# Scans and second normalisations of the last two groups placed inside the first sequence of the layers

**Trace summary.** One profiled execution on the slowest core, in us unless ns is written; L12 is line 12 of the kernel. 1 busy time (PEld: TensorE's weight loads), 2 busy tenths in 40 slices (PEclk: granted clock), 3 DMA queues, 4 the chain that ended last, 5 costly groups with the idle time before them and its releaser, 6 DMA issues. The chain is left out here.

```text
span 2133.0 us, 64819 instructions
## 1 busy us (share of the span) xinstructions
PE 1997.7 (94%) x21611; PEld 1395.9 (65%) x21611; DVE 1524.2 (71%) x3500; ACT 1693.9 (79%) x4280; POOL 1468.1 (69%) x1678
## 2 busy tenths in 40 slices
PE   5799999999999999999999999999999998988696
PEld 2466666666666666666666666666666665655486
DVE  5677777777777777777777777777777764788654
ACT  4589898989898989898989898989898985655355
POOL 6787878787878787878787878787878762244343
PEclk8899999999999999999999999999999998999888
DMA  3232223222233222323222322223544243000023
GB/s 83 59 74 53 59 69 84 62 59 52 60 83 76 55 59 52 91 62 69 52 59 69 84 62 59 52 60 83 119 98 102 52 104 84 2 12 12 13 62 107
DMA packets 191396, 138.95 MB, mean 65 GB/s; under 512 B 47758, under 2 KB 183636, under 8 KB 191172
## 3 DMA queue, kind: packets, MB, share of 16 engines
q1 hardware_dynamic: 189028, 133.09, 26.2%
q0 software_dynamic: 2272, 4.72, 0.7%
HBM read 28.36 MB, written 14.96 MB: 20 GB/s over the span
## 5 line engine op out<-in xcount | busy, mean ns | idle before, releaser
L722 ACT ACTIVATE pr<-bank,mx 128x64 f32<-128x64 f32 x1536 | 336.9, 348 | 0.3 <-DVE mx L824 0.2
L911 POOL TENSOR_TENSOR qr<-t 128x512 f32<-128x512 f32 x192 | 245.8, 1280 | 126.2 <-DVE t L804 119.5
L803 DVE TENSOR_TENSOR t<-bank,rot_t 128x512 f32<-128x512 f32 x384 | 263.0, 685 | 96.1 <-PE bank L565 90.7
L899 POOL TENSOR_TENSOR qr<-qr,rn 128x512 f32<-128x512 f32 x192 | 200.6, 1045 | 174.5 <-DVE rn L775 174.5
L804 DVE TENSOR_TENSOR t<-bank,rot_t 128x512 f32<-128x512 f32 x384 | 261.6, 681 | 0.0
L914 POOL TENSOR_TENSOR kr<-t 128x512 f32<-128x512 f32 x192 | 245.8, 1280 | 0.0
L917 POOL TENSOR_TENSOR sqh<-sq 128x512 f32<-128x512 f32 x192 | 245.1, 1277 | 0.0
L684 ACT ACTIVATE sq<-bank 128x512 f32<-128x512 f32 x192 | 114.4, 596 | 156.5 <-DVE t L804 156.3
L730 ACT ACTIVATE kBD<-bank 64x512 f32<-64x512 f32 x384 | 229.1, 597 | 3.1 <-PE bank L522 0.8
L565 PE MATMUL bank<-wqkv,xs 128*128 128x512 f32 x384 | 208.6, 625 | 10.7 <-ACT sq L684 3.8
L616 PE MATMUL bank<-kBD,qT 128*32 128x128 f32 x6144 | 207.5, 276 | 0.4 <-ACT bank L669 0.3
(11 more groups left out here) (243 smaller groups left out, 4333.0 us busy)
## 6 DMA issues: line engine op xcount, KB each, us to landing
vBD<-vS SPq DMA_DIRECT2D x1152, 64.0 KB, 2.0
vBD<-vS SPq DMA_DIRECT2D x576, 32.0 KB, 1.8
wqkv<-in_L_ffn_Wqkv_dram SPq DMA_DIRECT2D x12, 768.0 KB, 6.5
rows<-const SPq DMA_DIRECT2D x4, 2244.0 KB, 11.2
wo<-in_L_ffn_Wo_dram SPq DMA_DIRECT2D x12, 256.0 KB, 2.9
t<-rows SPq DMA_DIRECT2D x39, 66.0 KB, 1.9
vBD<-in_L_ffn_W_dram SPq DMA_DIRECT2D x1, 2048.0 KB, 8.6
vBD<-in_L_ffn_W_dram SPq DMA_DIRECT2D x8, 256.0 KB, 7.1
```

What stands on the lines that cost most here:

```text
L722: ins = act.activation(pr[:, slot % 2, hd, :], bank[5][:, hd * 64:(hd + 1) * 64], ACT.Exp, bias=mx[:, slot % 2, hd:hd + 1])
L803: dve.tensor_tensor(t1[:, m], src, tab[:, 0, :].unsqueeze(1).broadcast_to([P, HH, DH]), ALU.mult)
L899: pool.tensor_tensor(x, x, rn[:, slot, half * HH:(half + 1) * HH].unsqueeze(2).broadcast_to([P, HH, DH]), ALU.mult).then_inc(norm.sem, 1)
L911: pool.tensor_tensor(qr[:, slot].rearrange("p (h d) -> p h d", d=DH), t1[:, 0], t2[:, 0], ALU.add).then_inc(q_add.sem, 1)
```

**Old kernel.**

| | value |
|---|---|
| time, median of 3 (range) | 2139.51 us (2134.79 to 2140.08) |
| profiled execution, its own time | 2134.76 us |
| its span | 2133.0 us |
| busy in the span: TensorE, VectorE, ScalarE, GpSimd | 94%, 71%, 79%, 69% |

**Computes.**

```python
x: (8, 256, 128)
x = x + L0_attn(norm(x), Wz, bz, Wh, bh):
    z_pre = x @ Wz + bz; h_tilde = x @ Wh + bh; z = sigmoid(z_pre)
    return parallel_scan(1.0 - z, z * h_tilde)
x = x + L0_ffn(norm(x), ...):
    for i in range(6):
        x = attn_layer(shift_tokens(x), Wqkv[i], q_scale[i], k_scale[i], Wo[i]) + x
        x = ffn_layer(shift_tokens(x), ln_g[i], ln_b[i], W1[i], b1[i], W2[i], b2[i]) + x
x = x + L1_attn(norm(x), ...)
x = x + L1_ffn(norm(x), ...)
```

**Patch.** VectorE takes over the products of the first normalisation, between the moments of the groups. The start handles the scans and second normalisations so that groups 0 and 1 are scanned, and group 0 is normalised into `uT`, before the first pair. Scan 2 stands in unit 0 of the first pair and scan 3 in unit 2 (on VectorE ahead of the unit's last reduction, `ss`); the second normalisations of groups 1, 2 and 3 follow in the units and at the head of the second pair. Groups 2 and 3 use PSUM banks and SBUF tiles that the first pair leaves free, turns go to bank 6 and turns back to bank 7. The seeding of the score bank, the Exp table and the swap of late weights move to the end of the first pair, and the two bfloat16 casts of the causal mask and the identity from the start to the head of the second attention. The Sigmoid table is loaded ahead of the zeroing of `kBD`.

```diff
-        zs, za = ([t1[:, i].rearrange("p h d -> p (h d)"), qr[:, i, :]] for i in range(2))
-        zb, hs = ([t2[:, i].rearrange("p h d -> p (h d)"), qr[:, 2 + i, :]] for i in range(2))
...
+        zs, za, zb, hs = [[], [], [], []]
+        for a, b in ((t1, t2), (None, None), (pr, ob), (pr, ob)):
+            pair = (qr[:, 0, :], qr[:, 1, :], qr[:, 2, :], qr[:, 3, :]) if a is None else (*halves_of(a), *halves_of(b))
+            for x, y in zip((zs, za, zb, hs), pair):
+                x.append(y)
...
+        xn1 = [late[:, 0:512], late[:, 512:1024]] + [x[:, :, :].rearrange("p c k -> p (c k)")[:, 0:512] for x in (gs, hT)]
...
+        def wide_back(pe, w, g):
+            pe.wait_ge(w_norm.sem, w_norm.after(NGR * w + g))
...
+        def wide_normalise(dve, w, g):
+            dve.wait_ge(w_rs.sem, w_rs.after(NGR * w + g))
+            for t in range(g * TG, (g + 1) * TG):
+                ins = dve.tensor_scalar(wnorm[:, t, 0:D], xtok[:, t, :], wmv[:, t, 0:1], wy[:, t:t + 1], ALU.subtract, ALU.mult)
+            ins.then_inc(w_norm.sem, 1)
+        zh_bank = ((bank[0], bank[1]), (bank[2], bank[3]), (bank[3], bank[4]), (bank[3], bank[4]))
+        src_bank = (bank[4], bank[5], bank[5], bank[5])
...
+        def source_pe(pe, g):
+            if g:
+                pe.wait_ge(ld_x[g].sem, 16)
+            if g >= 2:
+                pe.wait_ge(gru_res.sem, gru_res.after(g - 1))
+            for t in range(TG):
+                mm = pe.transpose(src_bank[g][:, t * P:(t + 1) * P], xtok[:, TG * g + t, :], ident)
...
+        def gates_pe(pe, g):
+            pe.wait_ge(w_out.sem, w_out.after(g))
+            if g >= 2:
+                pe.wait_ge(z_sig.sem, z_sig.after(g - 1, 1))
+                pe.wait_ge(gru_b.sem, gru_b.after(g - 1))
+                pe.wait_ge(gru_res.sem, gru_res.after(0))
+            for m in range(2):
+                mm = pe.matmul(zh_bank[g][m][:, :], wzh[:, m, :], xn1[g], start=True, stop=True)
+            mm.then_inc(zh_done.sem, 1)
...
+        def gru_pe(pe):
+            pe.wait_ge(ld_x[0].sem, 32)
+            wide_back(pe, 0, 0)
+            source_pe(pe, 0)
+            pe.wait_ge(ld_gru.sem, 16 * 4)
+            gates_pe(pe, 0)
+            wide_back(pe, 0, 1)
+            source_pe(pe, 1)
+            gates_pe(pe, 1)
+            wide_back(pe, 0, 2)
+            wide_turn(pe, 0)
+            wide_back(pe, 0, 3)
+            wide_turn(pe, 1)
+            gates_pe(pe, 2)
+            source_pe(pe, 2)
+            wide_back(pe, 1, 0)
+        def weave_pe(pe, i, j):
+            if not (isinstance(i, int) and i == 0):
+                return
+            if j == 0:
+                wide_back(pe, 1, 1)
+                wide_turn(pe, 2)
+                gates_pe(pe, 3)
+                source_pe(pe, 3)
+            if j == 2:
+                wide_back(pe, 1, 2)
+                wide_turn(pe, 3)
...
+        def gru_act(act):
+            act.wait_ge(ld_gru.sem, 16 * 4)
+            wide_out(act, 0, 0)
+            wide_out(act, 0, 1)
+            gates_act(act, 0)
+            wide_out(act, 0, 2)
+            gates_act(act, 1)
+            keep_act(act, 0)
+            wide_out(act, 0, 3)
+            keep_act(act, 1)
+            gates_act(act, 2)
+            wide_out(act, 1, 0)
+        def weave_act(act, i, j):
+            if not (isinstance(i, int) and i == 0):
+                return
+            if j == 0:
+                wide_out(act, 1, 1)
+                keep_act(act, 2)
+                gates_act(act, 3)
+            if j == 2:
+                wide_out(act, 1, 2)
+                keep_act(act, 3)
+        def gru_dve(dve):
+            wide_moments(dve, 0, 0)
+            wide_moments(dve, 0, 1)
+            wide_normalise(dve, 0, 0)
+            wide_moments(dve, 0, 2)
+            wide_normalise(dve, 0, 1)
+            wide_moments(dve, 0, 3)
+            wide_normalise(dve, 0, 2)
+            dve.wait_ge(ld_gru.sem, 16 * 4)
+            scan_dve(dve, 0)
+            wide_normalise(dve, 0, 3)
+            scan_dve(dve, 1)
+            wide_moments(dve, 1, 0)
+            wide_moments(dve, 1, 1)
+            wide_normalise(dve, 1, 0)
+            wide_normalise(dve, 1, 1)
+        def weave_dve(dve, i, j):
+            if not (isinstance(i, int) and i == 0):
+                return
+            if j == 0:
+                scan_dve(dve, 2)
+            if j == 1:
+                wide_moments(dve, 1, 2)
+            if j == 2:
+                wide_normalise(dve, 1, 2)
+                scan_dve(dve, 3)
+            if j == 3:
+                wide_moments(dve, 1, 3)
+            if j == UPB:
+                wide_normalise(dve, 1, 3)
+                swap_weights(dve)
...
+        def gru_pool(pool):
+            for g in range(NGR):
+                wide_rsqrt(pool, 0, g)
+            pool.memset(vBD[:, 1], 0.0).then_inc(zeroed.sem, 1)
+            pool.wait_ge(ld_const.sem, 16)
+            turn_tables(pool, 0)
+            wide_rsqrt(pool, 1, 0)
+            wide_rsqrt(pool, 1, 1)
+            pool.wait_ge(zeroed_k.sem, 2)
+            pool.wait_ge(w_out.sem, w_out.after(NGR))
+            shifted_copy(pool, xs, 0, xs_part, 0).then_inc(xs_in.sem, 1)
+        def weave_pool(pool, i, j):
+            if not (isinstance(i, int) and i == 0):
+                return
+            if j == 1:
+                wide_rsqrt(pool, 1, 2)
+            if j == 3:
+                wide_rsqrt(pool, 1, 3)
...
         def layers_pe(pe):
-            pe.matmul(bank[5][:, :], ident, cst("rot"), start=True, stop=True).then_inc(s_set.sem, 1)
             for i, j, live, has, unit in units(pe):
+                if isinstance(i, int) and (i, j) == (0, UPB):
+                    pe.wait_ge(gru_res.sem, gru_res.after(NGR - 1))
+                    pe.wait_ge(gru_b.sem, gru_b.after(NGR - 1))
+                    pe.wait_ge(z_sig.sem, z_sig.after(NGR - 1))
+                    pe.matmul(bank[5][:, :], ident, cst("rot"), start=True, stop=True).then_inc(s_set.sem, 1)
+                if isinstance(i, int) and (i, j) == (1, 0):
+                    wide_back(pe, 1, 3)
+                if isinstance(i, int) and (i, j) == (1, 1):
+                    pe.wait_ge(w_keep.sem, w_keep.after(NGR - 1))
+                    pe.wait_ge(w_out.sem, w_out.after(2 * NGR - 1))
                 if has(F_Q):
...
+                weave_pe(pe, i, j)
                 if has(F_T) and j == UPB:
                     turn_qk(pe, i, j, live, has, unit)
...
-            act.wait_ge(s_set.sem, 1)
-            seed(0)
             for i, j, live, has, unit in units(act):
+                if isinstance(i, int) and (i, j) == (0, UPB):
+                    act.preload_act_table(ACT.Exp)
+                    act.wait_ge(s_set.sem, 1)
+                    seed(0)
+                if isinstance(i, int) and (i, j) == (1, 0):
+                    wide_out(act, 1, 3)
...
+                weave_act(act, i, j)
...
                                       rinv[:, par, :].unsqueeze(2).broadcast_to([P, HH, DH]), ALU.mult).then_inc(o_norm.sem, 1)
+                weave_dve(dve, i, j)
...
+                if isinstance(i, int) and (i, j) == (1, UPB):
+                    pool.wait_ge(w_out.sem, w_out.after(2 * NGR - 1))
...
                 if j == UPB and live(-1):
                     turn_tables(pool, i + 1)
+                weave_pool(pool, i, j)
...
         def lat_pool(pool):
             prepare(pool, 0, 0)
+            pool.tensor_copy(causal[:, :, :], cst("causal").rearrange("p (t q) -> p t q", t=NT)).then_inc(cast_done.sem, 1)
+            pool.tensor_copy(identb[:, :], ident).then_inc(cast_done.sem, 1)
             pool.memset(conesb[:, :, :], 0.0).then_inc(c_one.sem, 1)
             pool.wait_ge(c_one.sem, 1)
...
+            act.preload_act_table(ACT.Sigmoid)
             act.memzero(kBD[:, :, :, :, :]).then_inc(zeroed_k.sem, 1)
-            act.preload_act_table(ACT.Sigmoid)
             gru_act(act)
             act.wait_ge(zeroed_k.sem, 2)
-            act.preload_act_table(ACT.Exp)
             layers_act(act)
...
-            swap_weights(dve)
             layers_dve(dve)
             lat_dve(dve)
```

More of the change, by code:

```diff
@@ L191, in mixed_kernel, with halves_of @@
         con, crd = late[:, 0:SEQ], late[:, SEQ:2 * SEQ]
-        zs, za = ([t1[:, i].rearrange("p h d -> p (h d)"), qr[:, i, :]] for i in range(2))
-        zb, hs = ([t2[:, i].rearrange("p h d -> p (h d)"), qr[:, 2 + i, :]] for i in range(2))
+        def halves_of(t):
+            v = t[:, :, :, :].rearrange("p m h d -> p (m h d)")
+            return v[:, 0:512], v[:, 512:1024]
+        zs, za, zb, hs = [[], [], [], []]
[3 more added lines that the diff above has]
+                x.append(y)
         wst, wmv = sb("wst", [P, TILES, 6]), sb("wmv", [P, TILES, 2])
@@ L198, in mixed_kernel @@
         wnorm = attT[:, :, :].rearrange("p c k -> p (c k)").rearrange("p (t d) -> p t d", d=P)
-        xn1 = vS[:, :, :, :, :].rearrange("p j e q d -> p (j e q d)")
```

(167 more changed lines are left out.)

**Forecast.** Up to the first layer product, a chain through VectorE, TensorE, ScalarE and GpSimd bounds, no engine full. 18.4 - 6 - 3.5 = 9 us gained, less 1.1 for transposes and 0 to 1.3 for casts: about -7, giving 2132.5 us, between 2126 and 2138.5.

**Outcome.** Run time stayed within half a per cent, down by 0.36%.

The changed kernel takes 2130.32 us (median of 13 runs, 2127.43 to 2132.97), the kernel before 2138.04 us (13 runs, 2132.81 to 2140.81). The ratio is 0.9964, 95% interval 0.9955 to 0.9972: 7.7 us faster. The profiled execution after took 2131.08 us.

The account below looks back on a forecast made before the run.

Parts of the forecast that it names:

- the whole 18.4 us of an earlier start: First layer multiply on VectorE: near 31 us instead of 49.44, 18.4 us earlier.
- the whole loss: First pair of the layers: about 6 us lost after scan 2 and about 3.5 after scan 3.
- what the start gains reaches the end: After the start: the pipeline that follows keeps TensorE busy, so the start's gain should reach the end.
- An earlier first multiply: Start: second normalisation of group 0 done near 27 us, shifted copy near 29, first layer multiply near 31.
- the first gates at half clock: Start: the first gates were taken to run at half clock, 3.62 us.
- the next unit's product stands behind transposes and gates that wait for the scan: TensorE, first pair: after scan 2 unit 1 follows by about 12 us, 6 lost; after scan 3 about 3.5 lost.
- scans and moments mostly fit into VectorE's idle time: VectorE, first pair: it idles 2.60 us per unit before its reduction, so scans and moments mostly fit there.
- Scan 2 with product and sum: First pair, unit 0: scan 2 ready 5.2 us into the unit; a scan with product and sum takes about 2.8 us.
- The forecast of 9 us gained at the norms: End of first pair: norms start near 64 us instead of 72.53; 18.4 - 6 - 3.5 = 9 gained.
- The last transposes ahead of the second pair: Ahead of the second pair: the last transposes cost 1.1 us.
- The price of the bfloat16 casts in the tail: Tail: the casts, 1.04 us for the mask, move there, where 0 to 1.3 us shows.

**Why the prediction was right, and where its sizes were off.**

All five kernels side by side, by profile (us; ratios of the timed runs); the kernel before was profiled twice:

| kernel | first layer multiply | norms, first pair | second pair | last norms | span | ratio to before |
|---|---|---|---|---|---|---|
| before | 49.44 | 72.53 | 80.45 | 1738.6 | 2133.0 | 1 |
| before, second execution | 51.36 | 74.40 | 82.32 | 1740.3 | 2140.5 | |
| changed | 32.97 | 69.58 | 78.53 | 1736.5 | 2129.2 | 0.9964 |
| VectorE normalises, not interleaved | 44.73 | 67.72 | 75.64 | 1734.8 | 2127.8 | 0.9957 |
| interleaved, GpSimd normalises | 37.60 | 73.88 | 82.82 | 1740.7 | 2138.2 | 0.9996 |
| changed, woven work behind the next products | 31.32 | 60.44 | 69.53 | 1727.4 | 2122.3 | 0.9923 |

"Norms, first pair" is where the first pair ends on VectorE, "second pair" its first multiply there, "last norms" the end of the layers. "Interleaved" or "woven" means that scans and second normalisations of groups 2 and 3 stand inside the first pair.

- **Main cause of the gain.** It is the move of the first normalisation's products from GpSimd (3.15 us a group) to VectorE (1.08 us). With that part alone the kernel took 2131.02 us, as fast as the full change within the intervals (0.9957, 0.9943 to 0.9970, against 0.9964, 0.9955 to 0.9972); with the interleaving alone it took 2138.6 us, ratio 0.9996. The move alone brings the first layer multiply 4.7 us forward and the second pair 4.8. The prediction named both parts but put the whole 18.4 us of an earlier start and the whole loss in one sum, so it could not say that one part carries the gain and the other about cancels itself.
- **That what the start gains reaches the end held.** From the second pair to the last norms the order of the kernels stays, and the distances between them stay within 1 us: the changed kernel is 1.9 us ahead of before at the second pair and 2.1 at the last norms; with the woven work behind the next products it is 10.9 and 11.2 ahead; with VectorE normalising and nothing interleaved, 4.8 and 3.8.
- **An earlier first multiply, forecast at 31 us, came at 32.97.** The prediction counted only the first gates at half clock. The gates of group 2, which stand ahead of the second normalisation of group 0 in TensorE's and ScalarE's order, took 3.62 us as well, after TensorE had waited 2.10 us for scan 1, at a granted clock of 0.50 from 24.5 to 28.0 us (the level of 1.2 GHz):

```profile
23.60 1.12 PE L563 MATMUL bank<-const,xT 128*128 128x128 f32 x4 [2.10 <-DVE xT L651]
24.51 3.62 PE L623 MATMUL bank<-gs,wzh 128*128 128x512 f32 x4
```

  That alone does not explain the 2 us. The kernel with the woven work behind the next products has the same steps up to there; its gates of group 2 took 3.51 us, and its first multiply came at 31.32. It had shorter first gates (2.84 us against 3.75) and first scans (1.27 against 1.82). So the forecast lies inside what single executions of these steps show. The first gates, which the prediction took as half clock, show it by their length only: over their 3.62 us in the kernel before, the profile's granted clock reads 1.00.
- **The mechanism of the loss was right, its size too small.** The prediction said that the next unit's product stands behind transposes and gates that wait for the scan, for 6 us and 3.5 us; the distances between units grew from 5.9 to 13.5 us and from 5.7 to 11.1, so 7.6 and 5.4 were lost. With the woven work of TensorE and ScalarE issued behind the next unit's products, and nothing else changed, the first pair was 7.5 us shorter (29.1 us to the norms instead of 36.6) and the time fell to 2124.17 us. So the queue order cost a little more than half of the 13.5 us by which the first pair had grown.
- **That scans and moments mostly fit into VectorE's idle time went too far.** The other 6.0 us of growth stayed with the queue order mended. The pair of scans of group 2 took 2.73 us instead of 1.27 and the normalisation of group 2 took 3.01 instead of 1.08, both beside GpSimd's additions of the same unit. Scan 2 with product and sum ended 7.2 us into unit 0, not 5.2. The forecast of 9 us gained at the norms became 2.9.
- **The end of the sum.** The last transposes ahead of the second pair were priced at 1.1 us, and 1.0 was lost there: 2.9 us ahead at the norms, 1.9 at the second pair. The transposes were not alone in the way: VectorE's last normalisation and swap of late weights ended only 0.3 us before the multiply. The price of the bfloat16 casts in the tail (0 to 1.3 us in the sum) is not shown: with them in the start (VectorE normalises, not interleaved) the part from the last norms to the end is 393.0 us, with them in the tail (changed kernel) 392.7, but that part differed by 5.8 us between two executions of the kernel before.
- **Why the time still met the forecast: partly luck.** The sum had some 8 us left at the second pair (9 less 1.1). By the first profile of before the chain explains 1.9 us there, by the second profile (82.32) 3.8 us, of 7.7 us between the medians. The rest lies in stretches whose length differs between executions of one kernel: from the last norms to the end the kernel before took 394.4 us in one profile and 400.2 in the other, the other four 392.7 to 397.5. All four other kernels are 3 to 6 us further ahead by their medians than at the last norms against the first profile of before, and that profile is of an execution 3.3 us below the kernel's median beside the changed kernel (2134.76 against 2138.04). So most of the missing part is likely that one fast execution; where the usual execution of before loses it was not separated and stays open. The number 2132.5 was closer than its terms.

**What to carry to other kernels.**

Work woven into a pipeline is paid at the queue of each engine that carries it. Before an instruction that waits for another engine is placed, look at what stands behind it in program order: here moving two such groups behind the next unit's products was worth 6 to 8 us, beside 7.7 for the whole change. And split a change that has two parts before crediting it: the small move between engines carried the gain, and the large reordering paid only once its queue order was mended (2124.17 us against 2131.02 without it).

**What the runs showed of the hardware.**

VectorE's scans and products that read SBUF only were two to three times as long where GpSimd's additions or multiplications of two SBUF tiles ran beside them. In the changed kernel, GpSimd and then VectorE around unit 2 and after it:

```profile
54.78 1.26 POOL L1163 TENSOR_TENSOR kr<-t 128x512 f32<-128x512 f32 x1
56.01 1.25 POOL L1166 TENSOR_TENSOR sqh<-sq 128x512 f32<-128x512 f32 x1
...
66.35 1.27 POOL L1163 TENSOR_TENSOR kr<-t 128x512 f32<-128x512 f32 x1 [0.43 <-DVE t L1058]
```

```profile
11.83 1.08 DVE L601 TENSOR_SCALAR attT<-acc,wmv,wy 128x128 f32<-128x128 f32 x4
...
58.36 1.27 DVE L647 TENSOR_TENSOR_SCAN ob<-pr,ob 128x256 f32<-128x256 f32 x2
...
66.19 0.86 DVE L584 BATCH_NORM_STATS2 wst<-acc 128x6 f32<-128x128 f32 x4
...
72.47 3.01 DVE L601 TENSOR_SCALAR attT<-acc,wmv,wy 128x128 f32<-128x128 f32 x4
```

Four products take 1.08 us at 11.83, where GpSimd has only small operands, and 3.01 us at 54.59 (over the two additions shown) and at 72.47. The scans of group 3 (58.36), after GpSimd's additions have ended, take 1.27 us; those of group 2 (36.67), beside them, 2.73. Not every instruction is slowed: the moments at 66.19 took 0.86 us beside an addition, and the same 0.86 at 23.46, where GpSimd was idle. In the kernel before, GpSimd and VectorE:

```profile
21.16 3.60 POOL L1110 TENSOR_SCALAR attT<-acc,wmv,wy 128x128 f32<-128x128 f32 x4
...
29.26 3.52 POOL L1216 MEMSET vBD<- 128x4096 f32 x1
```

```profile
21.32 1.43 DVE L1192 TENSOR_TENSOR_SCAN t<-t 128x256 f32<-128x256 f32 x2
...
29.24 1.27 DVE L1192 TENSOR_TENSOR_SCAN t<-t 128x256 f32<-128x256 f32 x2
```

Beside a GpSimd memset, which reads nothing, the scans took 1.27 us. Beside GpSimd's product of the first normalisation they took 1.43 us, and GpSimd's product itself grew from 3.15 to 3.60 us. This is read from overlaps in the traces; no run took GpSimd's work away. The Trainium skill, SBUF — State Buffer, section "Who interferes with whom", says that a VectorE instruction with two SBUF inputs contends with a GpSimd instruction that reads SBUF, and not with one that only writes it. The trace agrees for the scans: 2.73 us beside the additions, 1.27 beside the memset. The same section of the Trainium skill says that a VectorE instruction in a two-port mode contends with GpSimd, and names tensor_scalar among those that can enter such a mode. The trace fits it with 3.01 against 1.08 us for the products; that they ran in that mode, no run here shows.

TensorE's half clock fell on the chain: in the changed kernel the gates of group 3 took 3.62 us after a wait of 3.92 us for scan 2 (granted clock 0.50 from 41.0 to 44.5 us, the level of 1.2 GHz), and 1.88 us where the next unit's products filled the wait down to 1.18 us (granted clock 1.00 from 38.9 to 40.8 us, the level of 2.4 GHz).
